# Projections to V and R as three 16-bit products, another source for the last statistics, and another order of the scans

### What is the reference?

```python
shifted = jnp.pad(hidden, ((0, 0), (1, 0), (0, 0)))[:, :-1]
k_in = hidden * time_mix_key + shifted * (1 - time_mix_key)
v_in = hidden * time_mix_value + shifted * (1 - time_mix_value)
r_in = hidden * time_mix_receptance + shifted * (1 - time_mix_receptance)
k = k_in @ Wk
v = v_in @ Wv
r = jax.nn.sigmoid(r_in @ Wr)
rwkv = _wkv(time_decay, time_first, k, v)      # a scan over the tokens with a running maximum
return r * rwkv @ Wo
...
h = layer_norm(x, ln1_g, ln1_b)
h = jnp.einsum('bsd,hd->bsh', h, ternary_quant(w1)) + b1        # 256 -> 1024
h = jax.nn.gelu(h, approximate=False)
h = layer_norm(h, ln2_g, ln2_b)
out = jnp.einsum('bsh,dh->bsd', h, ternary_quant(w2)) + b2      # 1024 -> 256
...
x = _layernorm(x + attention(x))
x = _layernorm(x + ffn(x))
```

### What was edited?

- The weights of V and R and the mixed inputs are split into a high bfloat16 or float16 part and a float16 rest, and from the third tile on their product is high x high, low x high and high x low. K stays in 32 bits. GpSimd makes the low weights once; VectorE makes the low inputs for each tile (`mix_lows`).
- The high part of the mixed inputs and of `u` is no longer a rounded copy but the upper 16 bits of each float32, read in place at a stride of 4 bytes; ScalarE's `high_u` goes.
- The sums of squares are turned by four transposes in place of eight products with a column of ones, and GpSimd adds four numbers for each token.
- The statistics of the last normalisation come from a row sum that VectorE's `z_part` gives beside its output, and from the accumulated squares of the deviations on ScalarE (`z_squares`); VectorE's `z_stats` goes.
- The order of VectorE's scans and mixes, of ScalarE's copies, and of `square_rows` on TensorE is another one.

```diff
+        mixed_lo = sb("mixed_lo", [P, 2, KC, TOK], F16)
+        wvr_hi = sb("wvr_hi", [P, 2, KC, H], F16)
+        wvr_lo = sb("wvr_lo", [P, 2, KC, H], F16)
...
         u = sb("u", [P, FC, TOK])
-        u_hi = sb("u_hi", [P, FC, TOK], BF16)
...
+        u_hi = u[:].rearrange("p c t -> p (c t)").bitcast(BF16).rearrange("p (c t s) -> p c t s", c=FC, s=2)[:, :, :, 1]
+        mixed_hi = mixed[:].rearrange("p w c t -> p (w c t)").bitcast(BF16).rearrange("p (w c t s) -> p w c t s", w=3, c=KC, s=2)[:, :, :, :, 1]
         w2_tern = x1c[:, 1:3].rearrange("p j q h -> p (j q) h")
         w2_full = w2_raw.rearrange("p (c h) -> p c h", c=FC)
...
-                    for c in range(KC):
-                        m = pe.matmul(kvr_ps[:, w, :], wkvr[:, w, c, h * P:(h + 1) * P],
-                                      mixed[:, w, c, :], start=(c == 0), stop=(c == KC - 1))
+                    if w == 0 or i < 2:
+                        for c in range(KC):
+                            m = pe.matmul(kvr_ps[:, w, :], wkvr[:, w, c, h * P:(h + 1) * P],
+                                          mixed[:, w, c, :], start=(c == 0), stop=(c == KC - 1))
+                    else:
+                        if n == 2 * KC:
+                            pe.wait_ge(wvr_done, 1)
+                        for c in range(KC):
+                            o, hi, lo = slice(h * P, (h + 1) * P), wvr_hi[:, w - 1, c], wvr_lo[:, w - 1, c]
+                            pe.matmul(kvr_ps[:, w, :], hi[:, o], mixed_hi[:, w, c, :], start=(c == 0), stop=False)
+                            pe.matmul(kvr_ps[:, w, :], lo[:, o], mixed_hi[:, w, c, :], start=False, stop=False)
+                        if h == 0:
+                            pe.wait_ge(mix_lo_done, 2 * (i - 2) + w)
+                        for c in range(KC):
+                            m = pe.matmul(kvr_ps[:, w, :], wvr_hi[:, w - 1, c, h * P:(h + 1) * P], mixed_lo[:, w - 1, c, :],
+                                          start=False, stop=(c == KC - 1))
                     m.then_inc(ready, 1)
...
-                    m = pe.matmul(kvr_ps[:, SUM_BANK, q:q + 1], sqrow[:, q * P:(q + 1) * P], ones[:, 0:1],
-                                  start=True, stop=True)
+                    m = pe.transpose(kvr_ps[:, SUM_BANK, q * P:(q + 1) * P], sqrow[:, q * P:(q + 1) * P], ident[:])
...
-                    down(i - 2, 0, Q)
+                    down(i - 2, 0, 3)
                     square_rows(i - 2)
+                    down(i - 2, 3, Q)
                 if here(i - 1):
...
-                act.activation(sq_tok[:], kvr_ps[:, SUM_BANK, 0:Q], ACT.Copy, scale=1.0 / 32).then_inc(sums_done, 1)
+                groups = kvr_ps[:, SUM_BANK, :].rearrange("p (q g r) -> p q g r", q=Q, g=4)[:, :, :, 0]
+                act.activation(sq_tok[:], groups, ACT.Copy).then_inc(sums_done, 1)
...
-                    act.wait_ge(lo_done, 2 * i)
+                    act.wait_ge(down_ready, Q * i)
...
-            def high_u(i, part):
-                f = slice(part * FC // 2, (part + 1) * FC // 2)
-                if later(i):
-                    act.wait_ge(down_ready, Q * i)
-                act.wait_ge(u_done, FC * i + FC // 2 * (part + 1))
-                act.activation(u_hi[:, f, :], u[:, f, :], ACT.Copy).then_inc(hi_done, 1)
...
+            def z_squares(i):
+                if later(i):
+                    act.wait_ge(rs3_done, i)
+                    act.wait_ge(zsq_done, i)
+                for q in range(Q):
+                    act.wait_ge(z_done, Q * i + q + 1)
+                    m = act.activation(dev[:, q], z_tok[:, q, :], ACT.Square, bias=zsum[:, q:q + 1], scale=-float(H),
+                                       accum_out=zsqs[:, q:q + 1])
+                m.then_inc(zsq_done, 1)
...
+                act.activation(wvr_hi[:], wkvr[:, 1:3], ACT.Copy).then_inc(wvr_hi_done, 1)
...
                 if here(i - 2):
                     copy_down(i - 2, 0)
+                if here(i - 2):
+                    copy_down(i - 2, 1)
                 if here(i):
                     act.preload_act_table_set("natural_log_exp_and_others")
                     weights(i)
-                if here(i - 2):
-                    copy_down(i - 2, 1)
+                if here(i - 3):
+                    z_squares(i - 3)
                 if here(i):
                     ln_den(i)
                     act.preload_act_table_set("gelu_and_others")
                 if here(i - 2):
                     copy_down(i - 2, 2)
+                    copy_rows(i - 2)
                     copy_down(i - 2, 3)
-                    copy_rows(i - 2)
-                if here(i):
-                    persists(i)
-                    gammas(i)
                 if here(i - 1):
                     if at(i, 1):
                         act.wait_ge(ln_cols, 1)
                     high_h(i - 1)
+                if here(i):
+                    persists(i)
                 if here(i - 2):
                     copy_sums(i - 2)
+                if here(i):
+                    gammas(i)
                 if here(i - 3):
                     z_end(i - 3)
                 if at(i, 1):
...
                 if here(i - 1):
                     if at(i, 1):
                         act.wait_ge(b1_done, 1)
-                    gelus(i - 1, 0, 5)
-                    high_u(i - 1, 0)
-                    gelus(i - 1, 5, FC)
+                    gelus(i - 1, 0, FC)
...
+            def mix_lows(i, w):
+                v.wait_ge(mix_done, 6 * i + 2 * (w + 2))
+                v.tensor_tensor(mixed_lo[:, w], mixed[:, w + 1], mixed_hi[:, w + 1], ALU.subtract).then_inc(mix_lo_done, 1)
...
                 f = slice(part * FC // 2, (part + 1) * FC // 2)
-                v.wait_ge(hi_done, 2 * i + part + 1)
+                v.wait_ge(u_done, FC * i + FC // 2 * (part + 1))
+                if later(i):
+                    v.wait_ge(down_ready, Q * i)
                 v.tensor_tensor(u_lo[:, f, :], u[:, f, :], u_hi[:, f, :], ALU.subtract).then_inc(lo_done, 1)
...
-                                           in1=x1c[:, j, q, :], op0=ALU.mult, op1=ALU.add).then_inc(z_done, 1)
-
-            def z_stats(i):
-                for q in range(Q):
-                    v.wait_ge(z_done, Q * i + q + 1)
-                    m = v.bn_stats(bn3[:, q, :], z_tok[:, q, :])
-                m.then_inc(bn3_done, 1)
-                v.wait_ge(bn3_done, i + 1)
-                settled(v)
-                for q in range(Q):
-                    m = v.bn_aggr(mv3[:, q, :], bn3[:, q, :])
-                m.then_inc(mv3_done, 1)
+                                           in1=x1c[:, j, q, :], op0=ALU.mult, op1=ALU.add,
+                                           accum_out=zsum[:, q:q + 1]).then_inc(z_done, 1)
...
                     norm_cols()
                 if here(i - 3):
                     z_part(i - 3, (j - 3) % JT)
-                    z_stats(i - 3)
                 if at(i, 1):
                     bias_consts()
-                if here(i):
-                    density(i)
-                    steps_of_v(i, j)
                 if here(i + 1) and not (at(i, 0) or at(i, 1)):
                     mix(i + 1, (j + 1) % JT, 0, 1)
+                if here(i + 1) and not (at(i, 0) or at(i, 1)):
+                    mix(i + 1, (j + 1) % JT, 1, 2)
+                if here(i):
+                    density(i)
+                if here(i + 1) and not (at(i, 0) or at(i, 1)):
+                    mix_lows(i + 1, 0)
                 if here(i):
                     gate_arg(i)
                 if here(i + 1) and not (at(i, 0) or at(i, 1)):
-                    mix(i + 1, (j + 1) % JT, 1, 3)
+                    mix(i + 1, (j + 1) % JT, 2, 3)
+                if here(i + 1) and not (at(i, 0) or at(i, 1)):
+                    mix_lows(i + 1, 1)
+                if here(i):
+                    steps_of_v(i, j)
                 if at(i, 0):
                     ternary_w2()
                 if at(i, 1):
                     centre_w2()
+                if here(i - 1):
+                    low_h(i - 1)
                 if here(i):
                     gaps(i)
-                if here(i - 1):
-                    low_h(i - 1)
                 if here(i):
                     wkv_c(i, j)
...
+            def value_weights():
+                g.wait_ge(wvr_hi_done, 1)
+                g.tensor_tensor(wvr_lo[:], wkvr[:, 1:3], wvr_hi[:], ALU.subtract).then_inc(wvr_done, 1)
...
+                g.tensor_tensor(sq_pair[:], sq_tok[:, :, 0:2], sq_tok[:, :, 2:4], ALU.add).then_inc(rs2_step, 1)
                 g.wait_ge(rs2_step, s + 2)
+                g.tensor_tensor(rs2[:, 3, :], sq_pair[:, :, 0], sq_pair[:, :, 1], ALU.add).then_inc(rs2_step, 1)
...
             def rs_ln3(i):
-                g.wait_ge(mv3_done, i + 1)
+                g.wait_ge(zsq_done, i + 1)
                 if later(i):
                     g.wait_ge(fin_done, i)
                 settled(g)
```

(52 more changed lines are left out.)

### What does the profiler show before the change?

One profiled execution on the slowest core, in us unless ns is written; L12 is line 12 of the kernel. 1 busy time (PEld: TensorE's weight loads), 2 busy tenths in 40 slices (PEclk: granted clock), 3 DMA queues, 4 the chain that ended last, 5 costly groups with the idle time before them and its releaser, 6 DMA issues.

```text
span 1219.8 us, 18417 instructions
## 1 busy us (share of the span) xinstructions
PE 1152.0 (94%) x6466; PEld 717.1 (59%) x6466; DVE 1068.3 (88%) x1693; ACT 986.8 (81%) x1304; POOL 443.8 (36%) x684
## 2 busy tenths in 40 slices
PE   5499999999999999999999999999999999999874
PEld 2356566655656665565666566666656666665553
DVE  6898999999999999999989999998999999999642
ACT  4587888898888889888888888888888888898853
POOL 2102443323444433344443334434333443423222
PEclk9699999999999999999999999999999999999888
DMA  8010101111110111111011111111111111100000
GB/s 280 1 35 18 36 19 52 53 52 53 49 39 18 53 52 53 53 40 44 22 53 53 52 52 36 41 29 53 53 52 53 35 34 36 35 19 18 18 18 35
DMA packets 47084, 54.83 MB, mean 45 GB/s; under 512 B 3600, under 2 KB 38544, under 8 KB 46992
## 3 DMA queue, kind: packets, MB, share of 16 engines
q1 hardware_dynamic: 46992, 53.66, 14.5%
HBM read 36.88 MB, written 16.78 MB: 44 GB/s over the span
## 4 chain that ended last, share of the span: by engine, by line
PE 86%; DVE 3%; issue 2%; ACT 2%; POOL 1%; ACTq 0%; POOLq 0%; DVEq 0%
PE kvr_ps L274 25%; PE row_ps L345 9%; PE row_ps L349 9%; PE row_ps L347 9%; PE up_ps L327 9%; PE up_ps L329 9%; PE row_ps L295 8%; PE kvr_ps L305 4%; PE kvr_ps L314 2%; PE up_ps L284 2%; ACT L610 0%; DVE e L682 0%; DVE u_lo L727 0%; ACT u_hi L525 0%; ACT proj L518 0%
## 5 line engine op out<-in xcount | busy, mean ns | idle before, releaser
L274 PE MATMUL kvr_ps<-mixed,wkvr 128*128 128x512 f32 x768 | 350.8, 600 | 17.3 <-DMA wkvr<-in_L_attn_Wr 10.4
L345 PE MATMUL row_ps<-w_hi,u_hi 128*128 128x257 f16 x1024 | 282.5, 276 | 6.8 <-DVE u_lo L727 6.2
L349 PE MATMUL row_ps<-w_hi,u_lo 128*128 128x257 f16 x1024 | 280.0, 273 | 0.0
L347 PE MATMUL row_ps<-w_lo,u_hi 128*128 128x256 f16 x1024 | 278.1, 272 | 0.0
L274 PEld LDWEIGHTS kvr_ps<-mixed,wkvr 128*128 128x128 f32 x768 | 141.7, 191 | 182.5 <-issue 163.3
L913 POOL TENSOR_TENSOR diff<-xT 128x1024 f32<-128x1024 f32 x32 | 60.6, 1895 | 445.5 <-DVE u_lo L727 425.8
L327 PE MATMUL up_ps<-hT_hi,w_tern 128*128 128x512 bf16 x512 | 195.6, 382 | 4.9 <-DVE hT_lo L721 4.8
L329 PE MATMUL up_ps<-hT_lo,w_tern 128*128 128x512 f16 x512 | 195.5, 382 | 0.0
L499 ACT ACTIVATE u<-up_ps,b1f 128x512 f32<-128x512 f32 x256 | 168.4, 687 | 26.0 <-PE up_ps L329 20.1
L727 DVE TENSOR_TENSOR u_lo<-u,u_hi 128x2048 f16<-128x2048 f32 x64 | 145.4, 2272 | 18.5 <-ACT u_hi L525 18.5
L663 DVE TENSOR_TENSOR_SCAN hist<-e,hist 128x512 f32<-128x512 f32 x64 | 87.4, 1404 | 59.2 <-ACT e L469 59.2
(11 more groups left out here) (113 smaller groups left out, 1917.9 us busy)
## 6 DMA issues: line engine op xcount, KB each, us to landing
x_tok<-in_hidden SPq DMA_DIRECT2D x32, 512.0 KB, 3.9
out<-z_tok SPq DMA_DIRECT2D x32, 512.0 KB, 3.2
xT<-in_hidden_by_channel SPq DMA_DIRECT2D x48, 256.5 KB, 4.5
xT<-in_hidden_by_channel SPq DMA_DIRECT2D x16, 256.0 KB, 4.3
u<-in_L_ffn_w SPq DMA_DIRECT2D x1, 1024.0 KB, 8.1
usq<-in_L_ffn_w SPq DMA_DIRECT2D x1, 1024.0 KB, 10.6
wkvr<-in_L_attn_Wk SPq DMA_DIRECT2D x1, 256.0 KB, 2.9
wkvr<-in_L_attn_Wv SPq DMA_DIRECT2D x1, 256.0 KB, 3.1
```

What stands on the lines that cost most here:

```text
L274: m = pe.matmul(kvr_ps[:, w, :], wkvr[:, w, c, h * P:(h + 1) * P], mixed[:, w, c, :], start=(c == 0), stop=(c == KC - 1))
L345: pe.matmul(row_ps[:, q % 2, 0:H + 1], u_hi[:, f, t], w2_hi[:, f, :], start=(f == 0), stop=False)
L347: pe.matmul(row_ps[:, q % 2, 0:H], u_hi[:, f, t], w2_lo[:, f, :], start=False, stop=False)
L349: m = pe.matmul(row_ps[:, q % 2, 0:H + 1], u_lo[:, f, t], w2_hi[:, f, :], start=False, stop=(f == FC - 1))
```

### What were the times without the change?

| | us |
|---|---|
| median of 3 runs (1220.55 to 1223.31) | 1221.22 |
| the profiled execution, its own time | 1221.55 |
| its span | 1219.8 |
| TensorE busy | 1152.0 (94%) |
| VectorE busy | 1068.3 (88%) |
| ScalarE busy | 986.8 (81%) |
| GpSimd busy | 443.8 (36%) |
| TensorE on the chain that ended last | 86% of the span |
| one copy of a 128-token group of `proj` on ScalarE, mean | 0.38 |

### Faster or slower?

The kernel needs nearly the same time, 0.35% more.

| | before | after |
|---|---|---|
| median, us | 1221.76 (6 runs) | 1226.03 (6 runs) |
| ratio of times | | 1.0035, 95% interval 1.0022 to 1.0048 |
| span of the profiled execution | 1219.8 | 1223.3 |
| mean step from the third `rwkv` to the last | 35.68 | 35.62 |
| first product to third `rwkv` | 102.83 | 110.01 |

The change makes the kernel slower by 4.3 us.

The account below looks back on a forecast made before the run. VectorE was to become the limit: 33.4 us of work, about 1.3 of waiting and 0.6 of small gaps give 35.3 us a tile, 0.4 less, or 12 us over 30 tiles; predicted 1208 us, range 1178 to 1232.

Parts of the forecast that it names:

- That TensorE's saving would not be the time's: TensorE: could go at about 33.7 us a tile, 2.0 us less, but VectorE becomes the limit, so only 0.4 us is gained.
- not 60: TensorE alone: 30 tiles at 2.0 us less would be 60 us, which the prediction did not expect.
- the sum of waits: VectorE before the exponentials: 1.84 + 1.8 + 0.4 - 2.8 = about 1.3 us of waiting stays in each tile.
- VectorE's work and small gaps: VectorE, each tile: 33.4 us of work, 0.5 us more than before, and 0.6 us of small gaps.
- The wait for the exponentials: VectorE ahead of the density scan: a wait of 1.84 us a tile before the change, about 1.3 us after.
- my own sum: Whole kernel: 0.4 us less a tile, or 12 us over 30 tiles; the time then predicted was 1208 us.
- The strongest other side: Up products stall 2 us, or stride-4-byte reads run slower; either adding 1 us a tile to VectorE gives 1239; slower 0.25.
- slow reads at a stride of 4 bytes: Weights and columns read at that stride may run slower; 1 us a tile more in VectorE's loop gives 1239 us.
- a gain by 30: All tiles: 0.4 us less a tile, counted as 12 us over 30 tiles.

### Why was the prediction wrong?

The prediction was 1208 us, in a range of 1178 to 1232, and the kernel takes 1226.03 us, 4.3 more than before, inside the range and on the other side of no change.

- **The cause of the outcome.** Steps hardly became shorter, 35.68 to 35.62 us, because ScalarE now makes a second copy of the down products ahead of the exponentials, and the first steps became 7.2 us longer (102.8 to 110.0 us from the first product to the third `rwkv`). With that copy alone put back behind the exponentials the kernel took 1211.96 us, ratio to before 0.992 (0.9905 to 0.9938), though its first steps were about as long (109.65 us). So the order of one 0.39 us copy decides between faster and slower.
- **That TensorE's saving would not be the time's: right, for another reason than given.** Its busy time fell by 2.07 us a step, with 2.0 forecast. With V and R in 32 bits again, everything else as changed, the kernel took 1241.17 us in its one run: the products are worth 15 us here, not 60, and the low subtractions that feed them cost 8.7 of that (1217.31 us without them). I expected TensorE to stand waiting for VectorE, for the mix of R and for the low part of the up products' input (`low_h`). It waits for ScalarE: 1.5 us a step for the copied rows of the squares and 0.6 us for the first Gelu.
- **The step that failed first: the sum of waits.** VectorE's work and small gaps were right, 34.0 us forecast and 35.58 - 1.70 = 33.9 measured. The wait for the exponentials was mis-sized: 1.3 us forecast, 1.70 measured. I counted the copy's 0.4 us but not what the copy itself waits for, 0.29 us each step, since TensorE has the second down group ready only then. With the copy put back the wait was 1.03 us, shorter by just these two, 0.39 + 0.29. The step came out 0.3 us longer than forecast, 9 us over 29 steps; with the 7.2 us of the first steps that is 16 of the 18 us by which the forecast is off. Another 1 us is that 1208 us stands below my own sum, 1221.2 - 12 = 1209.
- **The wrong model under it.** I let one engine's sum set the step. Without VectorE's low subtractions, 2.4 us less work on it in each step, the step fell by only 0.2 us, to 35.41, and the time to 1217.31 us; the work came back as waits, for the exponentials (2.1 us in place of 1.7) and for the logarithm (1.1 us) above all. Two loops of nearly one length run through the engines. In one VectorE works 27.6 us without a wait for another engine and then waits, by way of `u_lo`, the down products, the copy and the exponentials, for itself, 8.0 us: 35.6 in all. The other, 35.4 us, goes through the up products, att, the products of K, V and R, the down products, the same copy and ScalarE's queue to the first Gelu. With the copy put back neither holds any longer, and a third shows at 35.1 us, read from the trace and not tested: 29.8 us of VectorE's work from the density scan to the last `dlt`, the differences that the exponentials read, and 5.3 us of ScalarE from there to the next scan. With both edits together, the copy back and no low subtractions, the step was 34.61 us and the time 1191.94 in its one run.
- **The strongest other side, up products stalled by late Gelus: seen, but no price.** The stall is 0.6 us a step, not 2. With `z_end`, 2.0 us of ScalarE's work on the last normalisation, moved behind the Gelus it vanished and the time stayed at 1225.43 us (ratio 1.0032, 1.0019 to 1.0045): TensorE then waited 0.7 us for `u_lo` instead. The other half of that sentence, slow reads at a stride of 4 bytes, didn't come: the down products with the strided `u_hi` take 276 ns as before (275), and a V or R product with the strided input follows the last after 0.23 us, not 0.215. The Trainium skill, SBUF — State Buffer, section "Door 1: The DMA port swizzle", says how far one can stride for free depends on the type, 8 elements for bfloat16; the stride here is 2, and the trace agrees for weights, and nearly for columns.
- **The first steps: left out of the sum.** I multiplied a gain by 30 and gave the fill of the pipeline nothing. There 3.2 us go in step 0: 1.8 because GpSimd's one subtraction of the low weights overlaps a VectorE instruction, which takes 3.03 us in place of 1.23, and 1.1 because VectorE stands waiting for the logarithm, as the differences of V no longer fill that time; the other 0.3 lie ahead of VectorE's second scan of K, V and R (8.9 us after the first product, 8.6 before), and what took them isn't known. With both causes taken away VectorE's way from that scan to the first `rwkv` fell from 28.59 to 25.70 us, the 25.70 of before. The other 4.0 us are the low subtractions in steps 1 and 2, where no z statistics were there to be saved: without them these two steps took 68.6 us, as before (68.5), against 72.5. Taking both causes away in steps 0 and 1 left the time at 1224.17 us, still slower (ratio 1.0020, 1.0011 to 1.0029), since step 1 got a new wait of 1.3 us.

By the profiled executions: 7.2 us lost up to the third `rwkv`, 1.2 us of which this execution got back by an earlier first product (9.26 against 10.45 us), 1.9 us gained over 29 steps, 0.6 us gained at the end: 3.5 us, the difference of the spans.

### What carries over to other kernels?

In a software pipeline follow each queue round until it meets itself again, through every engine, before giving a saving a price: the step is the longest such loop. Where two are within 0.2 us, an edit in one of them pays almost nothing, an edit in both pays until the next loop binds, and two edits together can pay more than their sum. An engine's idle time shows what it waits for, not what a saving on it is worth. When a small instruction is moved ahead of something that another engine waits for, its price is its length and the wait for its own input. Price the first steps by themselves: what is added there has nothing to be set off against, and what steady steps hide can stand open.

### What did the runs show of the hardware?

GpSimd and VectorE stopped each other here for whole instructions. Before, most of GpSimd's instructions on four numbers a partition, in its chain for the second normalisation, took 0.2 us; now that the chain runs beside VectorE's long two-input instructions most take 1.0 to 1.2 us, one of those each. One of GpSimd's groups over 466 to 750 us, before and then after:

```profile
L950 POOL TENSOR_TENSOR rs<-rs 128x4 f32<-128x4 f32 x8 | 1.6, 203 | 0.6
```

```profile
L982 POOL TENSOR_TENSOR rs<-rs 128x4 f32<-128x4 f32 x8 | 9.7, 1217 | 0.0
```

Between 466 and 750 us no engine waited for the chain, so it cost nothing there; GpSimd's busy time over the whole kernel rose from 443.8 to 603.2 us. In step 0 GpSimd's subtraction stopped VectorE for 1.8 us. The Trainium skill, SBUF — State Buffer, section "SBUF: two separate sides", says the two share a port pair as an exclusive lock, held for the whole instruction, and that a VectorE instruction with two SBUF inputs takes it too against a GpSimd instruction that reads SBUF. The trace agrees in both directions, by 0.20 against 1.22 us and 1.23 against 3.03 us.
